# One comparison and one multiplication for the target one-hots of four edge chunks

### What is the reference?

```python
w_in = jax.ops.segment_sum(edge_w, dst, num_segments=n)
w_out = jax.ops.segment_sum(edge_w, src, num_segments=n)
c = edge_w * jax.lax.rsqrt(w_out[src] * w_in[dst])
...
msg = xs[src] * c[:, None]
agg = jax.ops.segment_sum(msg, dst, num_segments=n)
```

### What does the change do?

Before, each chunk had its own step that compares the window's node numbers with the chunk's targets and multiplies by the weight parts. Now one comparison makes `here`, 4 x 25 columns for the four chunks of a visit, and one multiplication spreads it over the three weight parts into all four slots of `oh_d`. The comparison stands first in the visit, then the source one-hot of chunk 0, the multiplication, and the source one-hots of chunks 1 to 3. A drain stands ahead of the comparison and another ahead of the multiplication. The multiplication waits until all four slots of its buffer have been used. The list of node numbers is held once and not three times.

```diff
@@ -82,8 +82,9 @@
         wpart = sb("n_wpart", [TR, NCP, PARTS], BF16)
         wfirst = [sb(f"n_wfirst{s}", [TR, 1], F32) for s in range(2)]
         iota_s = sb("n_iotas", [TR, OHW + 3], I16)
-        iota_d = sb("n_iotad", [TR, PARTS, WIN], I16)
-        nodes = [sb(f"n_nodes{s}", [TR, PARTS, WIN], F32) for s in range(2)]
+        iota_d = sb("n_iotad", [TR, WIN], I16)
+        nodes = [sb(f"n_nodes{s}", [TR, WIN], F32) for s in range(2)]
+        here = [sb(f"n_here{s}", [TR, VC, WIN], BF16) for s in range(2)]
 
         oh_s = [sb(f"n_ohs{par}", [TR, VC, OHW + 3], BF16) for par in range(2)]
         oh_d = [sb(f"n_ohd{par}", [TR, VC, PARTS * WIN], BF16) for par in range(2)]
@@ -198,8 +199,7 @@
             nc.gpsimd.memset(zero[:, :], 0.0).then_inc(s_ident, 1)
             nc.gpsimd.memset(eps[:, :], LN_EPS).then_inc(s_ident, 1)
             nc.gpsimd.iota(iota_s[:, :], pattern=[[1, OHW + 3]], base=0, channel_multiplier=0).then_inc(s_ident, 1)
-            nc.gpsimd.iota(iota_d[:, :, :], pattern=[[0, PARTS], [1, WIN]], base=0,
-                           channel_multiplier=0).then_inc(s_ident, 1)
+            nc.gpsimd.iota(iota_d[:, :], pattern=[[1, WIN]], base=0, channel_multiplier=0).then_inc(s_ident, 1)
             nc.gpsimd.iota(iota_w[:, :], pattern=[[WIN, 2]], base=0, channel_multiplier=WIN).then_inc(s_ident, 1)
             nc.gpsimd.iota(cnum_i[:, 0, :], pattern=[[1, NC]], base=1, channel_multiplier=0).then_inc(s_ident, 1)
             nc.gpsimd.iota(cnum_i[:, 1, :], pattern=[[-1, NC]], base=NC, channel_multiplier=0).then_inc(s_ident, 1)
@@ -230,7 +230,7 @@
             def window_nodes(par, w):
                 nc.gpsimd.tensor_copy(wfirst[par][:, :], wbase[:, bass.ds(w, 1)])
                 pool.drain()
-                nc.gpsimd.tensor_scalar(nodes[par][:, :, :], iota_d[:, :, :], wfirst[par][:, 0:1], None,
+                nc.gpsimd.tensor_scalar(nodes[par][:, :], iota_d[:, :], wfirst[par][:, 0:1], None,
                                         ALU.add).then_inc(s_nodes, 1)
 
             for w in range(2):
@@ -373,18 +373,29 @@
                 first, visits, before = window_range(dve, w)
                 with dve.Fori(0, visits) as v:
                     done = dve.snap((before + v) * VC)
-                    for h in range(VC):
-                        c = dve.snap((first + v * VC) % NC + h) if h else dve.snap((first + v * VC) % NC)
+                    c = dve.snap((first + v * VC) % NC)
+
+                    def sources(h):
                         dve.wait_ge(s_ohu[par], done + h + 1)
-                        nc.vector.tensor_scalar(oh_s[par][:, h, :], iota_s[:, :], edge_t[:, 0, bass.ds(c, 1)],
-                                                None, ALU.is_equal)
-                        dve.wait_ge(s_nodes, w + 1)
-                        nc.vector.scalar_tensor_tensor(
-                            out=oh_d[par][:, h, :].rearrange("p (m d) -> p m d", m=PARTS),
-                            in0=nodes[par][:, :, :], scalar=edge_t[:, 1, bass.ds(c, 1)],
-                            in1=wpart[:, bass.ds(c, 1), :].rearrange("p a m -> p (a m)").unsqueeze(2)
-                            .broadcast_to([TR, PARTS, WIN]),
-                            op0=ALU.is_equal, op1=ALU.mult).then_inc(s_ohr[par], 1)
+                        return nc.vector.tensor_scalar(oh_s[par][:, h, :], iota_s[:, :],
+                                                       edge_t[:, 0, bass.ds(dve.snap(c + h) if h else c, 1)],
+                                                       None, ALU.is_equal)
+
+
+                    dve.drain()
+                    dve.wait_ge(s_nodes, w + 1)
+                    nc.vector.tensor_tensor(here[par][:, :, :], nodes[par][:, :].unsqueeze(1).broadcast_to([TR, VC, WIN]),
+                                            edge_t[:, 1, bass.ds(c, VC)].unsqueeze(2).broadcast_to([TR, VC, WIN]),
+                                            ALU.is_equal)
+                    sources(0)
+                    dve.drain()
+                    dve.wait_ge(s_ohu[par], done + VC)
+                    nc.vector.tensor_tensor(oh_d[par][:, :, :].rearrange("p h (m d) -> p h m d", m=PARTS),
+                                            here[par][:, :, :].unsqueeze(2).broadcast_to([TR, VC, PARTS, WIN]),
+                                            wpart[:, bass.ds(c, VC), :].unsqueeze(3)
+                                            .broadcast_to([TR, VC, PARTS, WIN]), ALU.mult).then_inc(s_ohr[par], 1)
+                    for h in range(1, VC):
+                        sources(h).then_inc(s_ohr[par], 1)
 
             build(0, 0)
             for k in range(KD // 2, KD):
```

### What did one profiled run look like?

One profiled execution on the slowest core, in us unless ns is written; L12 is line 12 of the kernel. 1 busy time (PEld: TensorE's weight loads), 2 busy tenths in 40 slices (PEclk: granted clock), 3 DMA queues, 4 the chain that ended last, 5 costly groups with the idle time before them and its releaser, 6 DMA issues. The chain is left out here.

```text
span 1656.8 us, 29478 instructions
## 1 busy us (share of the span) xinstructions
PE 1444.6 (87%) x9818; PEld 1180.3 (71%) x9819; DVE 996.2 (60%) x1988; ACT 742.5 (45%) x1161; POOL 146.8 (9%) x254
## 2 busy tenths in 40 slices
PE   2898989779999999999999999999939995879993
PEld 1776767567887978879788797887928884656662
DVE  6777676546547376473764737547356665655553
ACT  3232322244656556455564555656530015554543
POOL 4444434300000000000000000000010000000000
PEclk9999999879999999999999999999969997899997
DMA  4222221240000000000000000000054555322121
GB/s 144 78 84 73 74 85 62 106 167 1 27 29 25 0 28 25 28 25 0 28 25 28 25 0 28 25 28 25 0 187 136 170 171 212 108 74 63 66 81 50
DMA packets 50883, 107.33 MB, mean 65 GB/s; under 512 B 16579, under 2 KB 31171, under 8 KB 50469
## 3 DMA queue, kind: packets, MB, share of 16 engines
q1 hardware_dynamic: 50852, 106.96, 19.0%
HBM read 74.70 MB, written 32.25 MB: 65 GB/s over the span
## 5 line engine op out<-in xcount | busy, mean ns | idle before, releaser
L1015 PE MATMUL a_psg<-a_x,a_wt 128*128 128x500 f32 (+1 forms) x1872 | 400.6, 365 | 12.7 <-DVE a_x L880 10.6
L1015 PEld LDWEIGHTS a_psg<-a_x,a_wt 128*128 128x128 f32 x1872 | 322.6, 196 | 71.7 <-issue 15.6
L891 DVE SCALAR_TENSOR_TENSOR a_r<-a_u,a_psf 125x512 f32<-125x512 f32 (+2 forms) x176 | 110.5, 628 | 183.1 <-ACT a_u L777 182.8
L777 ACT ACTIVATE a_u<-a_psf,a_cround 125x512 f32<-125x512 f32 (+2 forms) x176 | 112.9, 646 | 121.1 <-PE a_psf L1083 104.4
L379 DVE TENSOR_SCALAR n_ohs<-n_iotas,n_edget 125x1256 bf16<-125x1256 int16 x236 | 130.2, 552 | 45.8 <-issue 29.5
L1097 PEld LDWEIGHTS a_psa<-a_kv,a_qf 128*125 128x125 f32 x1280 | 145.3, 189 | 1.9
L1097 PE MATMUL a_psa<-a_kv,a_qf 128*125 128x65 f32 x1280 | 145.1, 271 | 0.0
L466 PE MATMUL n_psa<-n_ohd,n_ohs 125*128 125x75 bf16 x2320 | 106.6, 206 | 24.7 <-DVE n_ohd L382 20.0
L1351 PE MATMUL o_pso<-o_wt,o_oh 128*125 128x512 f32 x480 | 115.5, 400 | 3.9 <-DVE o_oh L1280 3.9
L783 ACT ACTIVATE a_qf<-a_u,a_cquarter 125x512 f32<-125x512 f32 (+2 forms) x176 | 117.9, 670 | 0.0
L466 PEld LDWEIGHTS n_psa<-n_ohd,n_ohs 125*128 125x128 bf16 x2320 | 93.8, 103 | 32.5 <-DVE n_ohd L382 31.0
(11 more groups left out here) (269 smaller groups left out, 2268.6 us busy)
## 6 DMA issues: line engine op xcount, KB each, us to landing
f_araw<-at_scr SPq DMA_DIRECT2D x12, 625.0 KB, 8.7
at_scr<-n_at SPq DMA_DIRECT2D x50, 125.0 KB, 1.9
n_xin<-in_x_dram SPq DMA_DIRECT2D x12, 512.0 KB, 4.3
o_x<-in_x_dram SPq DMA_DIRECT2D x12, 512.0 KB, 4.1
f_xin<-x_scr SPq DMA_DIRECT2D x12, 512.0 KB, 4.3
o_of<-o_scr SPq DMA_DIRECT2D x12, 500.0 KB, 6.0
y_scr<-n_y SPq DMA_DIRECT2D x10, 512.0 KB, 2.7
a_wraw<-in_wk_dram SPq DMA_DIRECT2D x10, 512.0 KB, 3.3
```

What stands on the lines that cost most here:

```text
L777: nc.scalar.activation(ub[n % 2][0:rows, 0:size], fea[UNIT[n] % 3][0:rows, 0:size], ACT.Identity, bias=c_round[0:rows, 0:1]).then_inc(s_u, 1)
L891: nc.vector.scalar_tensor_tensor(out=r, in0=u, scalar=ROUND, in1=fea[UNIT[n] % 3][0:rows, 0:size], op0=ALU.subtract, op1=ALU.subtract).the ...
L1015: ins = nc.tensor.matmul(bank[:, 0:size], wt[:, m, pw, k, :], xa[:, px, k, o:o + size], start=(n == 0), stop=(n == MM - 1))
```

### How fast was the old version?

| | |
|---|---|
| time, median of 3 | 1661.13 us (1659.59 to 1662.12) |
| profiled execution, its own time | 1658.54 us |
| its span | 1656.8 us |
| TensorE busy in the span | 1444.6 us (87%) |
| VectorE busy | 996.2 us (60%) |
| ScalarE busy | 742.5 us (45%) |
| GpSimd busy | 146.8 us (9%) |
| source one-hots, L379 | 236 of 552 ns, 130.2 us |
| target one-hots, L382 | 236 of 357 ns, 84.3 us |

### What was expected?

TensorE was taken to bound the node stage, waiting on VectorE's builds in two places only; 18 builds (ten second windows, eight second visits) at +0.2 us make 3.6 us, some hidden, so +2.5 us: 1663.5 us, range 1657 to 1669.

### Faster or slower?

Run time went up by 0.66%.

The changed kernel takes 1669.92 us, the median of 5 executions (1666.09 to 1677.13), and the kernel before 1660.34 us (1658.87 to 1662.12). The ratio is 1.0066, with a 95% interval of 1.0051 to 1.0080: about 11 us slower (0.0066 x 1660.34). The profiled execution took 1666.09 us, with a span of 1664.3 us. It is the fastest of the five; their mean granted clocks go with their times (0.941 in the fastest, 0.932 in the slowest).

The account below looks back on a forecast made before the run.

Parts of the forecast that it names:

- faster: Whole kernel: saved register work outweighs the drains, 0.25 us less a build, 1656.5 us; chance 0.18.
- The two steps in place of four: VectorE's build: four small steps, 0.8 us in all, become two of 0.27 and 0.47 us, together 0.74 us.
- The build in the second window of a tile: Ten node tiles, where TensorE eats chunks as they come: first step to last operand, about 2.75 us, grows by 0.2 us.
- the 0.1 us of register work: In each build: estimated cost of register work behind a drain that nothing hides, 0.1 us.
- the 0.2 us taken off for cheaper register work: In each build: perhaps 0.2 us saved on register work for later chunks, taken off about 1.2 us.
- the premise that only the way from the first step of a build to its last operand counts: Second windows of tiles and windows with a second visit: what counts is time from first step to last operand.
- +0.2 us for a second visit: Eight windows with a second visit: waiting for all four chunks is about even, so each such build grows 0.2 us.
- Other windows have 0.4 us or more of slack: Windows outside the ten second windows and eight second visits: 0.4 us or more of slack.

### Why was the prediction wrong?

The forecast was 1663.5 us, 2.5 us more, with a range to 1669; measured were 1669.92 us and a ratio of 1.0066, about 11 us more. Of the two directions the likelier one (slower, 0.37, against faster, 0.18) came true, but the likeliest outcome, within 0.2% (0.45), did not; the size was off four times, and the time lies outside the range.

**Main cause.** The two drains in each visit stop VectorE from running ahead: the register work that finds the addresses of the next step is then done while the engine stands idle. With the two drains alone put into the old kernel, its four joint steps untouched, the time rises from 1660.08 to 1677.04 us (ratio 1.0096). The loss of the changed kernel lies in the second window of each of the ten node tiles, where VectorE's build ends last, and in the ten products of TensorE that follow it: there the change cost 9.9 us, the two drains alone 10.4. In the changed kernel a visit takes 3.61 us where two follow each other, against 2.66; of the 0.95 us more, 0.86 are idle time behind the two drains (0.26 + 0.60). The Trainium skill, Perfetto Trace Analysis, Per-engine timelines, has the sequencer hand an engine instruction to a queue and decode on, but finish one like a drain itself before the next; the trace agrees, with idle time of 0.26 and 0.60 us put down to issue behind the drains and overlaps of 0.08 us without them.

**The two steps in place of four** were priced at 0.27 and 0.47 us. They took 0.26 and 0.47 us. That part of the sum held, and the busy time of VectorE even fell, from 996.2 to 989.4 us.

**The build in the second window of a tile** was to grow by 0.2 us up to its last operand. In one such window it grew by 0.28 us, from 2.75 to 3.03, and seven windows of one visit that ran at the full clock in both kernels, with TensorE's pause filled by extra matmuls, grew by 0.28 us on average. This was right as far as it went. In the sum behind it, the 0.1 us of register work and the 0.2 us taken off for cheaper register work came from no row, and no run shows either of them singly.

**The step that failed** is the premise that only the way from the first step of a build to its last operand counts. The drains were charged on that way alone: 0.09 us each, 0.08 of lost overlap each and 0.1 of register work. The idle time ahead of the next comparison was left out: 0.60 us where two visits follow each other, where there had been no gap at all. So "+0.2 us for a second visit" missed in the two second windows that have two visits: 14.80 us for both before, 18.61 after, 1.9 us more each. At a granted clock of 1.00, with the pause filled, one of them still took 8.46 us against 7.17. In the six other windows of two visits, where all four chunks of the first visit were ready, +0.2 us each was forecast and 26.23 us became 25.38: they got shorter, so the wait for all four slots cost nothing there.

**The first operand** was looked at only through the last, and TensorE's clock was no term of the sum. The first operand moved from 0.81 to 1.71 us after the first step, and TensorE's pause at the head of such a window from about 2.05 to 2.9 us. The longer pause by itself is harmless at the full clock: with the old kernel's TensorE merely held back for the second chunk, one such window took 4.50 us from head to end at a granted clock of 1.00, and 4.50 with the pause filled instead; in the changed kernel it took 4.72 at 1.00, which is the longer build. But in the stretches behind the pauses the granted clock falls to 0.50 (1.2 GHz), 40 matmuls take 2.72 us and not 1.89, and the ten products behind take up to 4.2 us and not 2.65. The products behind the ten windows took 35.04 us after, 31.95 before, and 26.48 in the old kernel with the pauses filled. The Trainium skill, TensorE: Matmul & The Clock Gate, Part 1, says that the array's default state is throttled and activity releases it; the filled runs agree, with a mean granted clock of 1.00 in the stage against 0.95.

**How much of the loss is the clock.** With the old kernel's TensorE held back for the second chunk, so that the pause grew to 2.7 us, the ratio was 1.0023 (1.0008 to 1.0039). With the pauses filled in both kernels the changed one still stood 1.0054 above the old, but its clock was not held everywhere: two of its ten windows had a granted clock of 0.83 and 0.79. An estimate from the windows at 1.00 in both filled kernels, eight times 0.28 us and twice 1.29, gives 4.8 us for the longer builds themselves. About half of the 9.9 us would then be the low clock. It comes with the drains too, since the drains alone cost 10.4 us in the same places.

**"Other windows have 0.4 us or more of slack"** held: the 34 other windows of one visit took 56.83 us against 56.89. VectorE's period from one build to the next rose from 3.28 to 3.62 us where nothing else slows it, under TensorE's 4.05. With the two drains alone in the old kernel, or with the first drain of the changed one moved ahead of the visit's last step, the period passed that in some windows (4.85 to 4.9 us), and they stretched to 62.2 and 62.95 us.

**What stays open**: the split between longer builds and clock is an estimate from single windows, and executions of the changed kernel scatter over 11 us with their clock. The longer pause has causes beside the drains: the comparison now stands ahead of the first source one-hot, and the multiplication is longer than a joint step. No kernel was run with another order of the steps, or with the wide steps and no drains.

### What carries over to other kernels?

In a loop whose addresses come from registers, price a drain by the idle time it opens up to the next instruction, and take the period from one build to the next as well as the way from its first step to its last operand. Fewer and wider steps cut the busy time of the steps themselves by 37.9 us (84.3 to 46.4), but of VectorE as a whole by 6.8 us only, and lost more than that in ten places where VectorE's build ends last. Then ask what TensorE does in the longer pause and what its clock is in the work behind it. If a drain is needed, look at how much engine work lies behind the last one: in this kernel the next window's register work had only that to hide under.

### What did the runs show of the hardware that was not expected?

- Two drains a visit, 59 builds' worth, cost 16 us of a kernel of 1660 us with every engine instruction unchanged.
- A drain moved from the head of a visit to ahead of its last step left less idle time between two visits of one window (0.40 us against 0.60) and more between two windows (1.08 us against 0.59), and made the kernel 10 us slower.
- Twenty useless matmuls (2.40 us) in each of ten pauses made the old kernel 5.3 us faster (ratio 0.9968, 0.9955 to 0.9980). In its trace the ten windows took 1.3 us less and the products behind them 5.5 us less.
